# A graph-attention kernel: work moved around the passage from layer 0's attention to the middle stage

## The diff under test

In layer 0's attention the score columns of layer 1 are computed in the first head, in unused PSUM columns of its four groups, and copied to SBUF at the drain in the second head; their two inputs are loaded before the other prefetches. TensorE waits on the value-split steps themselves, and the extra flag after them is gone. After the last head only its first half is drained and normalised in the attention stage, while TensorE runs 16 warming matmuls; the second half is done by VectorE in the middle stage, beside tiles 2 to 6. The product at the middle stage's start is replaced by 20 warming matmuls, and the weight splits stand later in the order of ScalarE and VectorE.

```diff
@@ -183,6 +185,9 @@
                              ).then_inc(rows_stored, 16)
             sp.wait_ge(rows_stored, 16 * per)
             load(1, 1)
+            if next_scores is not None:
+                for dst, src in next_scores[0]:
+                    sp.dma_start(dst, src).then_inc(wa_loaded, 16)
             for dst, src in prefetch:
                 sp.dma_start(dst, src).then_inc(prefetched, 16)
             with sp.Fori(0, PAIRS - 1) as m:
@@ -317,12 +322,9 @@
                         elif c:
                             dve.wait_ge(weighted, done + c)
                         weigh(m, b, c).then_inc(weighted, 1)
-                    else:
-                        if MT:
-                            dve.wait_ge(weighted, done + 3)
-                            negate(b, 0, MT // CH).then_inc(weighted, 1)
-                        dve.wait_ge(weighted, done + WEIGHT_STEPS)
-                        dve.sem_inc(parts_ready, 1)
+                    elif MT:
+                        dve.wait_ge(weighted, done + 3)
+                        negate(b, 0, MT // CH).then_inc(weighted, 1)
 
             def split_first(n):
@@ -338,8 +340,6 @@
                         negate(0, first, last).then_inc(weighted, 1)
                     else:
                         dve.sem_inc(weighted, 1)
-                dve.wait_ge(weighted, WEIGHT_STEPS * (n + 1))
-                dve.sem_inc(parts_ready, 1)
 
             def take_shift(m, b):
@@ -400,9 +400,13 @@
                                             words(mask[:, jts, half * QN:(half + 1) * QN]),
                                             ALU.bitwise_xor).then_inc(u_ready, 1)
 
-            def drain(u, half, g, b, with_mean=False):
+            def drain(u, half, g, b, with_mean=False, with_scores=False):
 
                 dve.wait_ge(group_done, NG * u + g + 1 + NG * UNITS)
+                if with_scores:
+                    nc.vector.tensor_copy(next_scores[1][:, SC * g:SC * g + SC],
+                                          psum[:, 4 * g * TW + 2 * W3:4 * g * TW + 2 * W3 + SC]).then_inc(wa_out, 1)
+                    dve.wait_ge(wa_out, g + 1)
                 if with_mean:
                     dve.wait_ge(mean_made, 1)
                     dve.wait_ge(shifted, 3)
@@ -513,7 +517,8 @@
                         if mean is None and not (isinstance(m, int) and m == 0):
                             dve.wait_ge(scaled_by_pool, 2 * m + b - 1)
                         for g in range(NG):
-                            drain(u, (half - 1) % UNITS, g, 1 - b if half == 0 else b, mean is not None and first and b == 1 and half == 0)
+                            drain(u, (half - 1) % UNITS, g, 1 - b if half == 0 else b, mean is not None and first and b == 1 and half == 0,
+                                  next_scores is not None and first and b == 1)
                     if mean is not None and not after and n == 6:
                         normalise(m, b, part=0)
                     if before and n == 1:
@@ -542,10 +547,9 @@
                 head(PAIRS - 1, b, last=True)
             if mean is None:
                 dve.wait_ge(scaled_by_pool, H - 1)
-                for part in range(2):
-                    for group in range(2 * part, 2 * part + 2):
-                        drain(H - 1, 0, group, 1)
-                    normalise(PAIRS - 1, 1, part=part)
+                for group in range(2):
+                    drain(H - 1, 0, group, 1)
+                normalise(PAIRS - 1, 1, part=0)
             else:
                 elu(PAIRS - 1, 1, part=0)
                 for group in range(2):
@@ -566,6 +570,15 @@
                                             v_sum[:, h * D1:h * D1 + D], start=False, stop=False)
                 last.then_inc(mean_made, 1)
 
+            def sum_scores(f):
+
+                wt, a_blk = (dst for dst, _ in next_scores[0])
+                if f == 0:
+                    pe.wait_ge(wa_loaded, 32)
+                for k in range(KT):
+                    nc.tensor.matmul(psum[:, 4 * f * TW + 2 * W3:4 * f * TW + 2 * W3 + SC], wt[:, k, rows(f)], a_blk[:, k, :],
+                                     start=False, stop=False)
+
             def moving(b, at):
 
                 return parts[:, b, at, :, :].rearrange("p x d c -> p x (d c)").bitcast(bf16)[:, :, 1::2]
@@ -573,12 +586,15 @@
             def unit(m, b, half):
                 u = 2 * UNITS * m + UNITS * b + half
                 if half == 0:
-                    pe.wait_ge(parts_ready, 2 * m + b + PIECES if u else 1)
+                    h = 2 * m + b
+                    pe.wait_ge(weighted, weighted_before(h + 1) if h else WEIGHT_STEPS)
                 for c in range(NC):
                     if u == 0 and c and CH * c in CUTS:
-                        pe.wait_ge(parts_ready, CUTS.index(CH * c) + 1)
+                        pe.wait_ge(weighted, WEIGHT_STEPS * (CUTS.index(CH * c) + 1))
                     if u == 1 and c == NC - 1 and mean is not None:
                         take_mean()
+                    if u == 0 and next_scores is not None and 3 <= c < 3 + NG:
+                        sum_scores(c - 3)
                     if c in m_chunks:
                         pe.wait_ge(t_ready, NC * u + c + 1)
                     else:
@@ -618,6 +634,9 @@
                 for b in range(2):
                     for half in range(UNITS):
                         unit(m, b, half)
+            if mean is None:
+                pe.wait_ge(group_free, NG * H + 1)
+                keep_warm(nc, ps[:, 0, :], ident, 16)
 
 
 def layer_norm_stats(nc, dve, x, b, stats, mv, var_eps, sems, t):
@@ -1161,18 +1180,16 @@
             for s in range(1, NT + 4):
                 if s < NT:
                     a_part(s)
+                if 3 <= s < NT + 3:
+                    h_part(s - 3)
+                if s - 1 < NT:
+                    exp_of(s - 1)
                 if s == 1:
                     for k in range(KT):
                         act.activation(w_parts[0][:, k, :, 0:QF], w[:, k, :].rearrange("p (q f) -> p q f", q=2),
                                        ACT.Copy).then_inc(w_high, 1)
-                    act.wait_ge(wa_summed, 1)
-                    act.activation(w_parts[0][:, :, :, QF:WQ],
-                                   ps[:, 7, 0:KT * SC].rearrange("p (k q c) -> p k q c", q=2, c=S2), ACT.Copy
-                                   ).then_inc(wa_high, 1)
-                if 3 <= s < NT + 3:
-                    h_part(s - 3)
-                if s - 1 < NT:
-                    exp_of(s - 1)
+                    act.activation(w_parts[0][:, :, :, QF:WQ], wa[:, :].rearrange("p (k q c) -> p k q c", q=2, c=S2),
+                                   ACT.Copy).then_inc(wa_high, 1)
                 if s >= 4:
                     if s >= 8 and s % GROUP == 0:
                         take_rows(s // GROUP - 2)
@@ -1218,6 +1235,47 @@
                                                ALU.add).then_inc(x_ready, 1)
                 dve.wait_ge(x_ready, t + 1)
                 layer_norm_stats(nc, dve, xs[:, t % 4, :], t % 2, stats, mv, var_eps, ln, t)
+
+            heads, last_d = 16, F // 16
+            late, values = slice(NT // 2, NT), slice((heads - 1) * last_d, F)
+            d1 = last_d + 1
+
+            def sum_last():
+
+                for n in range(2):
+                    banks = ps[:, 4 + 2 * n:6 + 2 * n, :].rearrange("p b (k w) -> p (b k) w", k=2)
+                    it = NT // 2 + 4 * n
+                    nc.vector.tensor_reduce(sums[:, it:it + 4, :].rearrange("p k (m d) -> p k m d", m=2),
+                                            banks[:, :, 0:6 * d1].rearrange("p k (m c d) -> p k m d c", c=3, d=d1),
+                                            AX.X, ALU.add).then_inc(last_half, 1)
+
+            def scale_last(step):
+
+                dve.wait_ge(last_half, 2 + step)
+                if step == 0:
+                    nc.vector.tensor_tensor(sums[:, late, d1:2 * d1], sums[:, late, d1:2 * d1],
+                                            ratio[:, late, heads - 1:heads].to_broadcast([P, NT // 2, d1]),
+                                            ALU.mult).then_inc(last_half, 1)
+                elif step == 1:
+                    nc.vector.tensor_tensor(sums[:, late, 0:d1], sums[:, late, 0:d1], sums[:, late, d1:2 * d1],
+                                            ALU.add).then_inc(last_half, 1)
+                elif step == 2:
+                    nc.vector.reciprocal(sums[:, late, d1:d1 + 1], sums[:, late, last_d:d1]).then_inc(last_half, 1)
+                else:
+                    nc.vector.tensor_tensor(v[:, late, values], sums[:, late, 0:last_d],
+                                            sums[:, late, d1:d1 + 1].to_broadcast([P, NT // 2, last_d]),
+                                            ALU.mult).then_inc(last_half, 1)
+
+            def split_w():
+
+                for k in range(KT):
+                    dve.wait_ge(w_high, k + 1)
```

(51 more changed lines are left out.)

## The computation

```python
h = relu(layernorm(x))
# layer 0: 16 heads of 32
seq = (h @ W_seq).reshape(N, 16, 32)
scores = leaky_relu(score1[:, :, None] + score2[:, None, :], 0.2)   # masked by adj
hidden = softmax(scores) @ seq                                       # per head
x = x + elu(hidden.reshape(N, 512) @ W_out + b_out)
# layer 1: 8 heads of 64, with its own W, a1, a2 (a factor of score columns: h @ (W_h a_h))
h = relu(layernorm(x))
Wh = h @ W;  e = leaky_relu(Wh a1 + Wh a2);  att = softmax(masked e)
x = x + mlp(elu(att @ Wh))
```

## The kernel as it stood

| | before |
|---|---|
| device time, median of 3 | 1110.02 us |
| lowest, highest | 1108.25, 1115.21 us |
| profiled execution: time / span | 1108.19 / 1106.0 us |
| mean granted TensorE clock | 0.988 |
| busy: TensorE / VectorE / ScalarE | 1050.3 (95%) / 940.4 (85%) / 802.3 us (73%) |
| 500 to 520 us: TensorE busy, granted clock | 14.84 us, 0.97 |
| 520 to 530 us | 10.00 us, 0.50 |
| 530 to 540 us | 6.64 us, 0.84 |
| 540 to 550 us | 10.00 us, 0.87 |
| 550 to 620 us | 70.00 us, 1.00 |

### Its profile

How to read it: one execution, slowest core, us unless ns; L and a number is a source line. 1 busy time by engine, 2 the same in 40 slices (tenths; PEclk the granted TensorE clock), 3 DMA queues, 4 the chain that set the end, 5 groups by cost and what they waited for, 6 DMA issues and landing times. The chain is left out here.

```text
span 1106.0 us, 32059 instructions
## 1 busy us (share of the span) xinstructions
PE 1050.3 (95%) x14104; PEld 1018.8 (92%) x14104; DVE 940.4 (85%) x1112; ACT 802.3 (73%) x734; POOL 85.9 (8%) x108
## 2 busy tenths in 40 slices
PE   9997899999999999998899979999999999999797
PEld 8887899999999999998799979999999999999685
DVE  5778999999999999996687758898898988986666
ACT  4666999999999999981333359696876967862553
POOL 1100011111111111100022220000000000000000
PEclk9999999999999999998899999999999999999999
DMA  9934111111111111101122110110101100000412
GB/s 368 341 130 161 40 40 41 40 40 46 67 46 41 40 40 41 41 3 31 57 96 77 58 42 1 40 39 2 39 1 40 39 2 39 8 33 21 152 57 95
DMA packets 20799, 70.18 MB, mean 63 GB/s; under 512 B 1856, under 2 KB 2496, under 8 KB 15680
## 3 DMA queue, kind: packets, MB, share of 16 engines
q1 hardware_dynamic: 20000, 67.12, 16.7%
q10 hardware_dynamic: 672, 1.11, 0.3%
HBM read 59.64 MB, written 8.59 MB: 62 GB/s over the span
## 5 line engine op out<-in xcount | busy, mean ns | idle before, releaser
L608 PE MATMUL ps<-a0parts,a0t_buf 128*128 128x99 bf16 (+1 forms) x4096 | 403.4, 213 | 17.0 <-DVE sums L414 12.6
L608 PEld LDWEIGHTS ps<-a0parts,a0t_buf 128*128 128x128 fp8e4 x4096 | 379.4, 96 | 19.7 <-issue 19.3
L264 ACT ACTIVATE a0t_buf<-s,a0shift 128x2048 int8<-128x2048 f32 x206 | 392.5, 1989 | 4.0 <-PE ps L609 1.8
L608 PE MATMUL ps<-a1parts,a1t_buf 128*128 128x195 bf16 x2048 | 363.6, 250 | 3.4 <-issue 3.4
L609 PE MATMUL ps<-a1parts,a1u_buf 128*128 128x195 bf16 x2048 | 363.6, 250 | 0.0
L609 PE MATMUL ps<-a0parts,a0u_buf 128*128 128x99 bf16 x3584 | 332.1, 207 | 0.0
L609 PEld LDWEIGHTS ps<-a0parts,a0u_buf 128*128 128x128 fp8e4 x3584 | 329.9, 96 | 0.0
L264 ACT ACTIVATE a1t_buf<-s,a1shift 128x1024 int8<-128x1024 f32 x253 | 264.7, 1134 | 1.3 <-ACT a1shift L250 1.2
L608 PEld LDWEIGHTS ps<-a1parts,a1t_buf 128*128 128x128 fp8e4 x2048 | 197.5, 96 | 4.0 <-issue 3.8
L609 PEld LDWEIGHTS ps<-a1parts,a1u_buf 128*128 128x128 fp8e4 x2048 | 197.3, 96 | 0.2
L385 DVE TENSOR_TENSOR a0t_buf<-a0t_buf,mask 128x2048 uint16<-128x2048 uint16 x128 | 155.3, 1213 | 9.8 <-DVE a0parts L300 6.1
(11 more groups left out here) (185 smaller groups left out, 1340.6 us busy)
## 6 DMA issues: line engine op xcount, KB each, us to landing
s<-s_rows SPq DMA_DIRECT2D x22, 1024.0 KB, 4.8
t_adj<-in_adj_t SPq DMA_DIRECT2D x16, 1024.0 KB, 7.5
t_xs<-in_x SPq DMA_DIRECT2D x16, 256.0 KB, 5.1
m_xs<-in_x SPq DMA_DIRECT2D x16, 256.0 KB, 2.8
x<-m_xs SPq DMA_DIRECT2D x16, 256.0 KB, 2.0
mask<-x SPq DMA_DIRECT2D x4, 1024.0 KB, 9.1
out<-mask SPq DMA_DIRECT2D x8, 512.0 KB, 2.8
t_wt<-in_wt_seq ACTq DMA_DIRECT2D x1, 1024.0 KB, 7.8
```

What stands on the lines that cost most here:

```text
L264: act.activation(t_buf[:, half, jt, :].bitcast(i8), s1[:, b, half * QN:(half + 1) * QN], ACT.Sign if mean is not None else ACT.Identity, b ...
L608: nc.tensor.matmul(out_t, t_tile, t_values, start=(jt == 0 and first_in_bank), stop=False)
```

## Measured

Faster: a run takes 1.3% less time than it did.

The changed kernel takes 1098.38 us (median of 4 runs, 1094.29 to 1100.94) against 1110.76 us (1108.25 to 1115.21) for the kernel before: the ratio is 0.987, with a 95% interval of 0.984 to 0.991. That is 12 us less where 3.5 were forecast. The profiled execution took 1099.81 us, its span is 1097.8 us.

The account below looks back on a forecast made before the run. TensorE bounds the middle stage once tiles flow, and VectorE sets when they start. Passage 3.2 plus heads 2, less copies 1.2 and products 0.5, gives 3.5 us less: 1106.5 us, range 1101 to 1110.5.

Parts of the forecast that it names:

- the heads are paced by VectorE: Layer 0's heads: VectorE has hardly a gap, and TensorE waits for its drains, 12.6 us in all.
- the wait on its own step costs: Layer 0's heads: VectorE's wait on its own last step before each head's flag is gone, counted as 2 us saved.
- The size of that term: Layer 0's heads: of 5.6 us standing at VectorE's wait before each head's flag, 2 us counted as saved.
- The passage from the last head to the middle stage: Last head to middle stage: 1.1 us from the start, 4.0 from the third tile, 1.9 given back; net 3.2 us.
- The stage started 1.2 us earlier: Middle stage's start: forecast to move from 519.3 to about 518.2 us, 1.1 us earlier, with warming keeping TensorE to 517.9.
- the third tile came 4.4 us earlier after that start: Middle stage: third tile's low part forecast about 16.0 us after the start instead of 20.0, 4.0 us gained.
- 1.7 us were given back: Middle stage: two moved reduces, 1.87 us, stand ahead of the fourth tile's low part and give 1.9 us back.
- The costs in the first heads: Layer 0: four copies with waits in the second head cost 1.2 us, 16 small products in the first about 0.5.
- The prediction's case for a slower kernel: Score products delay the first head; late splits and reduces keep TensorE idle and at half clock longer: about 1113 us.

## Looking back

### Why the prediction missed: a wait on VectorE paced layer 0's heads

The main cause of the 12 us is a detail: after the last step that splits a head's values, VectorE no longer waits for that step and no longer raises a flag for TensorE, which now waits on the step itself. With this alone, the kernel before fell from 1111.55 to 1101.55 us; with this alone undone, the changed kernel rose from 1098.38 to 1107.66 us. Two heads took 51.97 us with the wait and the flag and 50.62 without.

- That the heads are paced by VectorE, and that the wait on its own step costs: right. TensorE's wait for the drains fell from 12.6 to 2.1 us, VectorE's idle time ahead of the mask from 9.8 to 1.6 us.
- The size of that term: wrong, and this is the step that failed. The prediction said "of the 5.6 us that stand there I count 2". The stretch between the second and the 15th drain became 8.2 us shorter. (With the wait and the flag gone from the kernel before, the time to the first drain fell by 0.8 us as well.) Two things were missed. The idle time at the heads' ends was listed under two releasers, 5.6 us under the split step and 2.4 us under ScalarE's compare, mostly in turn from head to head; both went with the wait, and their sum of 8.0 us is nearly the gain. With the wait and the flag back in the changed kernel the labels stand the other way round, 2.7 and 5.3 us, again 8.0. And nothing had to be taken off: VectorE had no other wait in these heads, so each us of it shortened the head. TensorE could follow, as it was busy for 50.28 us of each two heads, before and after. Little more is to be had there in this way: of the 50.62 us that two heads take now, TensorE is busy for 50.28, ScalarE for 50.24 and VectorE for 50.03.
- What in it costs: with the wait alone put back the drains' stretch is 6.7 us longer, with the flag alone 0.5 us. From the start of the last split step to the start of the next mask it is 0.55 us with the wait, and 1.02 us where the loop's end lies between, against 0.18 and 0.23 without. One reading that fits is that behind the wait the set-up of the next instruction, and at the loop's end the branch, can no longer be done ahead of time; the traces show only the gap, so what fills it is not shown. The Trainium skill (VectorE: DVE Perf Modes, "The DRAIN you can't avoid") says that a semaphore after each of eight chained copies took no longer than one after the last. For the flag alone the trace agrees in the loop's body, 0.17 us against 0.18; the wait, which the next instruction did not need, cost 0.37 us there and 0.79 us at the loop's end.
- The passage from the last head to the middle stage, 3.2 us forecast: 3.9 us measured, the same with the wait and the flag back (134.52 us against 138.48). With only the wait and the flag gone, and the passage's code as before, it took 138.09 us, 0.4 less, so its gain is known only to that. The stage started 1.2 us earlier (forecast 1.1), the third tile came 4.4 us earlier after that start (forecast 4.0), and 1.7 us were given back (forecast 1.9): TensorE now waits 1.64 us for the fourth tile, for which it did not wait before. So the order of VectorE's work in the middle stage was read rightly. Neither the 36 warming matmuls nor the later weight splits earned this: in one execution each, the passage was 1.2 us shorter without the warming and 0.8 us shorter with the splits in their old place. By elimination the gain comes from the score-column product and the second half of the last head leaving the path; no run takes these two apart.
- The costs in the first heads, 1.7 us forecast: about 0.3 us. With the wait and the flag gone in both kernels, the score products made the time to the first drain 0.2 us longer, and the four small copies of their results, with their waits, made the next head 0.1 us longer. TensorE had 3.7 us of gaps without a releaser between 86 and 130 us, and 0.4 us are left, 0.3 us with the wait and the flag back: the products fit into them. With the wait and the flag in both kernels the copies cost 0.7 us, so what they cost depends on it.
- The prediction's case for a slower kernel, 1113 us, was a late first head and a TensorE idle and at its half clock for longer at the middle stage's start. It did not come: the granted clock stayed at 1.00, which is the 2.4 GHz level, from 510 to 530 us, where it had been 0.50 from 520 to 530 us; it fell to 0.66 from 530 to 535 us, behind the wait for the third tile. Nor would the clock alone have cost that: without the warming it fell to 0.64 and 0.68 from 510 to 520 us, and the passage was shorter all the same.
- The remaining 1.1 us came behind the middle stage, where the prediction had no term. The wait and the flag are gone in layer 1's attention too: from the warming ahead of it to the start of its last drain it took 373.6 us before and 373.2 us with both back in the changed kernel, 372.7 with the wait alone, and 372.4 us in all five kernels without the wait. What follows that drain took 80.4 to 82.1 us in the eight traces, with no relation to the change. Together 8.2, 0.8, 3.9 and 1.1 us less the 0.3 us of the costs make 13.7 of the 13.8 us that the two traces show behind the first transform.

### What to carry to other kernels

An engine should wait only for what its next instruction needs. If it waits for its own last result merely to raise a flag for another engine, let that engine wait on the result's own semaphore: VectorE paced the loop here, so the gap cost in full, and most at the loop's end (0.79 us against 0.37 us).

Sum the idle time ahead of an instruction over all its releasers before sizing it. When two of them take turns, the label does not tell whose removal counts: here 2.4 us stood under ScalarE, and went with a wait of VectorE's.

Warming matmuls are to be priced by the wait that follows: here TensorE waited over 4 us for VectorE a few microseconds on, with the warming and without, and the passage was 1.2 us shorter with the slow clock than with the warming. That is one execution without it.

### What the runs showed of the hardware

A wait of VectorE on its own last instruction, one of 0.26 us, raised the start-to-start time to the next VectorE instruction from 0.18 to 0.55 us, and from 0.23 to 1.02 us where a loop's end lay between. Without the wait the loop's end added 0.05 us to it, with the wait 0.47 us. The Trainium skill (Advanced Engine Details and Errata, "Control Flow Timing") gives 51 ns for a plain branch and 108 ns for a compare and branch; no run here times a branch by itself.

A flag raised by VectorE with no wait ahead of it cost almost nothing in the loop's body (0.17 us from start to start) and 0.11 us at the loop's end. The first transform, which no kernel here changes, let VectorE begin layer 0 at 87.8 to 93.4 us, with a granted clock of 1.00 in the first 20 us in the fastest and 0.83 to 0.91 in the others.
